# Turning tiles as two 64-row halves in the second attention of an audio tower

### What is the reference?

```
def _L1_attn_ref(v, WQ, WK, WV, Wout, bout):      # v: layernorm(h), 64 samples x 128 tokens x 64
    q = (v @ WQ).reshape(B, S, 8, 64)
    k = (v @ WK).reshape(B, S, 8, 64)
    val = (v @ WV).reshape(B, S, 8, 64)
    scores = einsum('bshc,bthc->bsth', q, k) * SCALE
    A = softmax(scores, axis=2)
    u = einsum('bsth,bthc->bshc', A, val).reshape(B, S, 512)
    return u @ Wout + bout
h = h + _L1_attn_ref(_layernorm(h), ...)
```

### What was edited?

The turn of a 128 x 128 tile becomes two turns of 64 rows, each against a 64 x 64 part of the identity, with 64 columns moved instead of 128. Row half r goes to bank 4 + r, so the turned tile's two halves of 64 columns lie in two banks, and `prob` is laid out by half. The inputs are turned in the same way into banks 0 and 1, except in round 0. A semaphore instruction (`settle`) now stands between the waits and the turns. `HALVES` are rows 0 to 63 and rows 64 to 127, `C` is 64.

```diff
+def turn_rows(eng, m, bank, at, source, second=None):
+
+    for r, rows in enumerate(HALVES):
+        mm = eng.transpose(m.ps[:, (bank + r) if second is None or r == 0 else second[0],
+                                (at if second is None or r == 0 else second[1]):
+                                (at if second is None or r == 0 else second[1]) + C],
+                           source[rows, :], m.cst[rows, AT["ident"][0] + rows.start:AT["ident"][0] + rows.stop])
+    return mm
...
     def pe(self, eng, g, b):
...
+        settle(eng, m)
         for s in range(TS):
-            mm = eng.transpose(m.ps[:, self.bank, s * P:(s + 1) * P], self.twin[b][:, s, :], col(m, "ident"))
+            if isinstance(g, int) and g == 0:
+                mm = eng.transpose(m.ps[:, self.bank, s * P:(s + 1) * P], self.twin[b][:, s, :], col(m, "ident"))
+            else:
+                mm = turn_rows(eng, m, self.bank, s * C, self.twin[b][:, s, :])
         mm.then_inc(self.turn_ps.sem, 1)
...
     def act(self, eng, g, b, free):
...
+            self.nc.scalar.activation(to[:, :].rearrange("p (s r t) -> p r s t", r=2, t=C),
+                                      m.ps[:, self.bank:self.bank + 2, 0:TS * C].rearrange("p r (s t) -> p r s t", t=C),
+                                      ACT.Identity).then_inc(self.xs_sb.sem, 1)
...
-    prob = [sb(f"prob{b}", [P, H, P]) for b in range(2)]
+    prob = [sb(f"prob{b}", [P, 2, H, C]) for b in range(2)]
...
         def lag1(g, b, s):
             eng.wait_ge(prob_sb.sem, prob_sb.at(g, s) if s else prob_sb.at(g - 1))
             eng.wait_ge(exp_sb.sem, exp_sb.at(g, s + 1))
+            settle(eng, m)
             for j in range(H):
-                mm = eng.transpose(m.ps[:, 4 + j // 4, (j % 4) * P:(j % 4 + 1) * P], ex[s % 2][:, j, :],
-                                   col(m, "ident"))
+                mm = turn_rows(eng, m, 4, j * C, ex[s % 2][:, j, :])
...
-                for rows in HALVES:
-                    mm = eng.matmul(m.ps[rows, 6 + j // 4, (j % 4) * P:(j % 4) * P + W], prob[s % 2][:, j, rows],
+                for r, rows in enumerate(HALVES):
+                    mm = eng.matmul(m.ps[rows, 6 + j // 4, (j % 4) * P:(j % 4) * P + W], prob[s % 2][:, r, j, :],
...
-            nc.scalar.activation(prob[s % 2][:, :, :], m.ps[:, 4:6, :].rearrange("p a (j t) -> p (a j) t", t=P),
+            nc.scalar.activation(prob[s % 2][:, :, :, :].rearrange("p r j t -> p r (j t)"), m.ps[:, 4:6, :],
```

More of the change, by code:

```diff
@@ L2028, in pe @@
         eng.wait_ge(self.xs_sb.sem, self.xs_sb.at(g - 1))
+        settle(eng, m)
         for s in range(TS):
-            mm = eng.transpose(m.ps[:, self.bank, s * P:(s + 1) * P], self.twin[b][:, s, :], col(m, "ident"))
+            if isinstance(g, int) and g == 0:
+                mm = eng.transpose(m.ps[:, self.bank, s * P:(s + 1) * P], self.twin[b][:, s, :], col(m, "ident"))
+            else:
+                mm = turn_rows(eng, m, self.bank, s * C, self.twin[b][:, s, :])
         mm.then_inc(self.turn_ps.sem, 1)
     def act(self, eng, g, b, free):
+        m, to = self.m, self.xs[b]
         eng.wait_ge(self.turn_ps.sem, self.turn_ps.at(g))
         eng.wait_ge(free.sem, free.at(g - 2))
-        self.nc.scalar.activation(self.xs[b][:, :], self.m.ps[:, self.bank, :], ACT.Identity).then_inc(self.xs_sb.sem, 1)
+        if isinstance(g, int) and g == 0:
+            self.nc.scalar.activation(to[:, :], m.ps[:, self.bank, :], ACT.Identity).then_inc(self.xs_sb.sem, 1)
+        else:
+            self.nc.scalar.activation(to[:, :].rearrange("p (s r t) -> p r s t", r=2, t=C),
+                                      m.ps[:, self.bank:self.bank + 2, 0:TS * C].rearrange("p r (s t) -> p r s t", t=C),
+                                      ACT.Identity).then_inc(self.xs_sb.sem, 1)
 def attention1(nc, ctx, m):
```

### Where does the old version spend its time?

How to read it: one execution, slowest core, us unless ns; L and a number is a source line. 1 busy time by engine, 2 the same in 40 slices (tenths; PEclk the granted TensorE clock), 3 DMA queues, 4 the chain that set the end, 5 groups by cost and what they waited for, 6 DMA issues and landing times. The chain is left out here.

```text
span 951.7 us, 35425 instructions
## 1 busy us (share of the span) xinstructions
PE 908.5 (95%) x12664; PEld 663.9 (70%) x12664; DVE 701.8 (74%) x1984; ACT 639.6 (67%) x1214; POOL 517.9 (54%) x815
## 2 busy tenths in 40 slices
PE   8899987998899999999999998999999999989998
PEld 3355656776677888888888884566666666558887
DVE  6677657878475588788787878988888888975553
ACT  2356567888666677777787767777777777743444
POOL 0010127887664778878878785555556555462110
PEclk9899999999998999999999999999999999999999
DMA  7533000000000000000000000000000000000001
GB/s 165 169 68 99 1 1 2 1 0 1 2 0 3 2 3 1 0 0 0 0 0 0 1 3 1 2 2 0 0 0 0 0 0 0 2 2 24 21 17 29
DMA packets 10657, 14.82 MB, mean 16 GB/s; under 512 B 8864, under 2 KB 9120, under 8 KB 9760
## 3 DMA queue, kind: packets, MB, share of 16 engines
q1 hardware_dynamic: 10400, 13.36, 5.8%
q10 hardware_dynamic: 192, 0.59, 0.3%
HBM read 11.85 MB, written 2.10 MB: 15 GB/s over the span
## 5 line engine op out<-in xcount | busy, mean ns | idle before, releaser
L1948 ACT ACTIVATE e_hid<-ps,cst 128x512 f32<-128x512 f32 x256 | 155.3, 688 | 54.2 <-PE ps L1710 54.2
L1645 POOL TENSOR_TENSOR e_acc<-e_acc,e_part 128x512 f32<-128x512 f32 x96 | 122.2, 1273 | 34.3 <-DVE e_part L1876 27.6
L1722 PEld LDWEIGHTS ps<-ew,e_hid 128*64 128x64 f32 x4096 | 124.8, 138 | 21.9 <-issue 10.4
L1722 PE MATMUL ps<-ew,e_hid 128*64 128x64 f32 x4096 | 133.8, 224 | 0.0
L1710 PE MATMUL ps<-e_xs,ew 64*128 64x256 f32 x1024 | 129.7, 393 | 0.0
L1876 DVE TENSOR_TENSOR e_part<-ps,e_wt 128x512 f32<-128x512 f32 x128 | 86.8, 687 | 46.2 <-PE ps L1722 40.3
L1710 PEld LDWEIGHTS ps<-e_xs,ew 64*128 64x128 f32 x1024 | 94.7, 189 | 15.7 <-issue 3.1
L2153 POOL TENSOR_TENSOR a_sum<-a_part 128x256 f32<-128x256 f32 x64 | 46.9, 733 | 87.3 <-DVE a_part L2263 87.2
L2223 PEld LDWEIGHTS ps<-cst,a_ex 128*128 128x128 f32 x512 | 55.1, 140 | 49.1 <-issue 49.1
L2252 DVE TENSOR_REDUCE a_rmax<-ps 128x8 f32<-128x1024 f32 x64 | 78.1, 1221 | 15.1 <-PE ps L2215 13.8
L2255 DVE TENSOR_TENSOR a_diff<-ps,a_rmax 128x1024 f32<-128x1024 f32 x64 | 78.4, 1224 | 2.9
(11 more groups left out here) (275 smaller groups left out, 1975.7 us busy)
## 6 DMA issues: line engine op xcount, KB each, us to landing
x_in<-x_dram SPq DMA_DIRECT2D x12, 384.0 KB, 6.4
cst<-cst_dram SPq DMA_DIRECT2D x1, 3101.0 KB, 14.9
out_dram<-e_res SPq DMA_DIRECT2D x16, 128.0 KB, 2.0
ew<-ew_dram SPq DMA_DIRECT2D x1, 1024.0 KB, 8.3
x_in<-x_dram SPq DMA_DIRECT2D x5, 192.0 KB, 4.9
x_in<-x_dram ACTq DMA_DIRECT2D x3, 192.0 KB, 4.1
ew<-ew_dram SPq DMA_DIRECT2D x1, 512.0 KB, 9.2
cst<-cst_dram SPq DMA_DIRECT2D x1, 448.0 KB, 8.5
```

Source lines behind the costliest of these rows:

```text
L1645: eng.tensor_tensor(acc[:, :, :, :], acc[:, :, :, :], part[n % RING][:, :, :, :], ALU.add).then_inc(sum_sb.sem, 1)
L1722: mm = eng.matmul(m.ps[rows, 6 + n % 2, to:to + C], hid[e % 8][:, a:a + C], w2[:, e * C:e * C + C], start=True, stop=True)
L1948: nc.scalar.activation(hid[e % 8][:, :].rearrange("p (r t) -> p r t", r=2), m.ps[:, 4 - 2 * (n % 2):6 - 2 * (n % 2), j * 256:(j + 1) * 256 ...
```

### What were the times without the change?

| | before |
|---|---|
| time, median of 3 runs | 952.54 us |
| span of the profiled execution | 951.7 us |
| TensorE matmul (PE) busy | 908.5 us, 95% |
| TensorE weight load (PEld) busy | 663.9 us, 70% |
| VectorE (DVE) busy | 701.8 us, 74% |
| ScalarE (ACT) busy | 639.6 us, 67% |
| GpSimd (POOL) busy | 517.9 us, 54% |
| PE busy on the turn of the exponentials (L2223) | 70.2 us, 512 instructions |
| PE busy on the turn of the inputs (L2030) | 9.8 us, 64 instructions |
| ScalarE on the copies of the turned tiles (L2313) | 65.6 us, 64 instructions |

### What was expected?

TensorE was taken to bound the second attention; saving 0.15 to 0.18 of 0.23 us a sample over 64 samples, about 10 us, gave 942.5 us, 8 times in 10 within 932 to 954 us.

### Faster or slower?

The kernel now needs 0.81% less time.

| | before | after |
|---|---|---|
| time, median (runs) | 953.06 us (4: 950.66 to 954.65) | 944.88 us (4: 942.51 to 947.61) |
| ratio | | 0.9919, 95% interval 0.9897 to 0.9940 |
| span of the profiled execution | 951.7 us | 940.7 us |
| PE busy | 908.5 us | 882.0 us |
| DVE busy | 701.8 us | 698.9 us |

What follows compares the result with a forecast made beforehand.

Steps and rivals of the forecast that it cites:

- TensorE bounds the attention: Second attention: TensorE, busy 49.67 of 50 us, sets the time, so its savings reach the end until VectorE's chain limits.
- The change of array shape leaves draining and a bare load: Between piece or scores and turn: 0.09 us draining plus 0.14 us bare load a sample; 0.15 to 0.18 us gained.
- The halved turn gains nothing by itself: In the turn: half the columns moved twice as often; sixteen half loads take what eight whole ones take, no gain.
- VectorE's slack of 0.7 us a slot covers the gain: Second attention: VectorE needs roughly 0.83 of a 4.05 us slot, so some 0.7 us slack lets TensorE's saving through.
- The semaphore instruction might keep loads from running ahead: Ahead of the turns: drain and bare load stay, 0.1 us a sample is added, 959 us; slower had chance 0.13.
- The turned inputs gain nothing: Turn of the next inputs: it already follows a turn, so no change of array shape goes and the gain is zero.

### Why the prediction came out as it did

The main cause of the outcome: TensorE's queue, which was full in the second attention (busy 49.67 of 50 us), lost one of its changes of array shape a sample, and the half turns run side by side. From the piece (64-row matmuls that prepare the next round's operands) through the turn of the eight tiles to the sums it took 1.45 us instead of 1.99, 0.54 us a sample less, some 35 us in all. Only 8 us reach the end (944.88 against 953.06 us), since VectorE's chain, which waits for GpSimd in program order, became the limit. Runs show both halves of this. With one of the sixteen half turns made whole again, on a version that turns all upper halves first and took 945.49 us, the kernel took 957.96 us. With VectorE's statistics moved behind its division the changed kernel took 934.38 us, and the kernel before with the same move 950.92 us, where it was 953.29 us without. So the wait ahead of the statistics accounts for some 11 us of those that do not reach the end. What holds the other 16 is open.

The time forecast, 942.5 us in a range of 932 to 954, held, and so did the direction. Two of the steps failed, and they nearly offset each other: TensorE saved three times what was forecast, and VectorE let through a quarter of it. That the time came so near the forecast is luck in that part.

- TensorE bounds the attention: right, as the 49.67 busy us of 50 show, and the 2.4 us that moving the statistics gained without the change.
- The change of array shape leaves draining and a bare load, 0.23 us a sample, of which 0.15 to 0.18 would be gained: right in kind, and near in size. Two changes of shape put back cost 0.31 us of TensorE's queue, about 0.16 each. The Trainium skill, TensorEngine Tiling (Array Packing), section Key Properties, states that a change of tiling mode drains TensorE; the trace agrees: the whole turn's load starts only when the piece is through, after 0.76 us without a load, where half loads start under the piece.
- The halved turn gains nothing by itself, since sixteen half loads take what eight whole ones take (0.05 against 0.10 us a step): this step failed. Side by side the half loads step by 0.031 us, and the term set at zero was about 0.3 us a sample on TensorE: with all upper halves first, which takes most of the pairs apart, the turn took 0.88 us instead of 0.59. The 0.05 us came from other 64-row matmuls, of two records each, whose steps were taken as even. In program order these alternate between the two row halves, and two loads of the kernel before take 0.19 us together, as long as one, and four take 0.30 us (views that end at 877.5 and at 877.6):

```profile
877.42 0.19 PEld L2376 LDWEIGHTS ps<-cst,e_xs 64*128 64x128 f32 x2
877.42 0.30 PEld L2376 LDWEIGHTS ps<-cst,e_xs 64*128 64x128 f32 x4
```

So they already ran side by side, and 0.05 is the mean of next to nothing within a pair and 0.11 us from pair to pair. A pair of half turns takes about 0.06 us. On the same rows a half turn steps by 0.060 us, so that sixteen would take longer than eight whole ones. The same section of the Trainium skill's page states that tiles of the array load and multiply in parallel; the two steps, 0.031 and 0.060 us, agree.
- VectorE's slack of 0.7 us a slot covers the gain: this step failed too. The slack was a mean of busy time over 50 us, for a slot of 4.05 us where the mean was 4.20. It held waits in VectorE's own order which do not shrink with TensorE's queue: the wait for GpSimd ahead of the statistics grew from 11.9 to 20.9 us between 600 and 830 us, with 1.27 to 1.36 us in one slot of each of two rounds looked at. There a round's slots take 3.78, 3.72, 3.75 and 4.81 us, and a shorter turn does not shorten them: turning all upper halves first made the turn 0.29 us longer and left the time at 945.49 us.
- The semaphore instruction might keep loads from running ahead (959 us): it did not. The first half loads start at 709.29, under a piece whose turn begins at 709.72. What that instruction costs by itself was not measured.
- The turned inputs gain nothing: in the time, not told apart. Their turn now waits for ScalarE's copy, 5.1 us between 600 and 830 us, as one more place where TensorE arrives early.

### What carries over to other kernels?

When an engine is full, count the changes of array shape in its queue: one cost about 0.16 us here, more than a whole turn's step of 0.10, and keeping neighbours in one shape lets the next loads start under the work ahead. Before you carry a mean step from one group of instructions to another, look at single records: a mean of 0.05 us hid pairs that ran side by side. Before summing a saving, look at the engine next in line not by its busy share but by its chain through a whole round, with the waits that its own program order holds; a wait that costs little today can set the limit tomorrow. Here moving one instruction behind another, worth 0.2% before, was worth 1.2% after.

### What did the runs show of the hardware?

- Turning a float32 tile of 128 x 128 takes a step of 0.10 us whole. A half of 64 rows takes 0.060 us behind another on the same rows; an upper and a lower half, which here also write two banks, load together in the 0.14 us of one, so the mean step is 0.031 us. The loads of sixteen halves are done in 0.61 us where those of eight wholes take 0.86 us.
- Float32 matmuls on opposite 64 rows pair up in the same way in the kernel before: two loads take 0.19 us together, as long as one.
- Going from the 64-row shape to the whole array and back cost TensorE 0.31 us beyond the work, even around one single turn.
